# A transformer layer with a mixture of experts: the normalised rows of five layer norms are written by POOL instead of DVE

**Profiler page.** The page is one execution under the profiler, slowest core; times in us unless marked ns, Lnnn a source line. Parts: engine busy times, 40 slices in busy tenths (PEclk is TensorE's granted clock), DMA queues, the critical chain, the costliest instruction groups (busy, mean ns, idle before and its releaser), DMA issues.

```text
span 690.7 us, 11641 instructions
## 1 busy us (share of the span) xinstructions
PE 552.5 (80%) x3814; PEld 436.6 (63%) x3814; DVE 415.1 (60%) x913; ACT 272.7 (39%) x529; POOL 262.9 (38%) x253
## 2 busy tenths in 40 slices
PE   4668699688896988997979898578799999999500
PEld 4456466456675655764656564477699999899500
DVE  6856465384674875855858563356855557775533
ACT  2121244243451333532433445435456666565100
POOL 6734132251230331412307762133277124641473
PEclk9676799799998899997997855899999999999855
DMA  7286939388397485792965853333479668984242
GB/s 252 61 106 78 153 53 170 84 150 122 70 178 125 59 141 107 92 178 68 153 93 127 226 176 115 99 108 103 135 241 290 219 198 243 290 262 141 82 124 81
DMA packets 71896, 99.36 MB, mean 144 GB/s; under 512 B 8320, under 2 KB 51872, under 8 KB 71840
## 3 DMA queue, kind: packets, MB, share of 16 engines
q1 hardware_dynamic: 64928, 79.74, 52.7%
q0 software_dynamic: 6912, 18.88, 9.0%
HBM read 35.55 MB, written 37.75 MB: 106 GB/s over the span
## 4 chain that ended last, share of the span: by engine, by line
PE 52%; DMA 15%; DVE 15%; POOL 7%; issue 6%; ACT 3%; SPq 2%; DVEq 0%; POOLq 0%; ACTq 0%
PE bank L1364 12%; DMA qstack<-qlat_lo 10%; PE bank L1423 6%; PE bank L664 5%; PE bank L702 5%; PE bank L685 5%; PE bank L634 4%; PE bank L721 3%; DVE rowmax L942 3%; PE bank L1295 3%; DVE prod L923 2%; POOL xg_dram L1266 2%; PE bank L687 2%; PE bank L1384 2%; PE bank L666 2%
## 5 line engine op out<-in xcount | busy, mean ns | idle before, releaser
L942 DVE TENSOR_REDUCE rowmax<-bank 128x1 f32<-128x512 f32 (+3 forms) x176 | 108.7, 637 | 56.6 <-PE bank L666 56.2
L801 ACT ACTIVATE probs<-bank 128x512 f32<-128x512 f32 x160 | 93.1, 597 | 104.1 <-PE bank L687 102.4
L539 POOL TENSOR_TENSOR prod<-prod 128x512 f32<-128x512 f32 x28 | 35.1, 1272 | 183.2 <-DVE prod L923 183.2
L664 PE MATMUL bank<-kstack,qstack 96*128 96x512 f32 (+3 forms) x256 | 96.3, 421 | 7.1 <-DVE rowmax L942 6.4
L685 PE MATMUL bank<-qstack,kstack 97*128 97x512 f32 (+3 forms) x256 | 96.6, 429 | 4.4 <-DMA qstack<-rowmaxT 4.4
L1266 POOL DMA_INDIRECT xg_dram<-xrow,slot x64 | 64.1, 1001 | 61.6 <-DVE slot L1231 42.8
L1364 PE MATMUL bank<-wex,xb_hi 128*128 x384 | 72.1, 286 | 2.5 <-issue 2.4
L664 PEld LDWEIGHTS bank<-kstack,qstack 96*128 96x128 f32 x256 | 55.9, 221 | 27.6 <-DVE rowmax L942 16.9
L685 PEld LDWEIGHTS bank<-qstack,kstack 97*128 97x128 f32 x256 | 59.0, 230 | 8.1 <-DMA qstack<-rowmaxT 5.7
L1378 DVE TENSOR_TENSOR hs<-bank,hs 128x256 f32<-128x256 f32 x64 | 27.1, 423 | 58.9 <-ACT hs L1373 58.7
L1364 PEld LDWEIGHTS bank<-wex,xb_hi 128*128 128x128 f32 x384 | 60.0, 192 | 3.9 <-issue 3.4
(11 more groups left out here) (187 smaller groups left out, 1272.7 us busy)
## 6 DMA issues: line engine op xcount, KB each, us to landing
xg_dram<-zrow SPq DMA_DIRECT2D x48, 256.0 KB, 9.0
xg<-xg_dram SPq DMA_DIRECT2D x48, 256.0 KB, 3.2
y_dram<-ysb SPq DMA_DIRECT2D x48, 256.0 KB, 3.3
qstack<-qlat_hi SPq DMA_DIRECT2D x32, 256.0 KB, 7.8
kstack<-krope_hi SPq DMA_DIRECT2D x64, 128.0 KB, 5.0
wstage<-in_experts SPq DMA_DIRECT2D x18, 384.0 KB, 3.5
qstack<-qlat_lo SPq DMA_DIRECT2D x16, 256.0 KB, 9.3
kstack<-krope_lo SPq DMA_DIRECT2D x32, 128.0 KB, 4.6
```

Of the source, the lines that this page charges most:

```text
L664: nc.tensor.matmul(bank[:, col:col + width], qstack[g % NSTACK][0:96, h0 + h, i * P:(i + 1) * P], kstack[g % NSTACK][0:96, h0 + h, 0:width ...
L801: nc.scalar.activation(probs[:, k % P_SLOTS, :], st_banks[k % 3][:], ACT.Exp, scale=SCORE_SCALE).then_inc(st_exp, 1)
L942: nc.vector.tensor_reduce(rowmax[:, h0:h0 + heads, i], mx_banks[k % 2][:, 0:heads * width].rearrange("p (h w) -> p h w", h=heads), AX_X, A ...
```

**Timings so far.**

| | before |
|---|---|
| median of 3 runs (lowest to highest) | 693.39 us (692.47 to 695.42) |
| profiled execution, its time | 692.57 us |
| profiled execution, its span | 690.7 us |
| busy: TensorE | 552.5 us (80%) |
| busy: DVE | 415.1 us (60%) |
| busy: ScalarE | 272.7 us (39%) |
| busy: POOL | 262.9 us (38%) |
| chain that ended last: TensorE / DMA / DVE / POOL | 52% / 15% / 15% / 7% |

**Task.**

```python
h = tok_emb[tokens] + positions                  # (4, 512, 256)
h = h + attention(layernorm(h))                  # norm1
h = h + experts(layernorm(h))                    # tail
def layernorm(x):
    return (x - mean(x)) / sqrt(var(x) + 1e-5)
```

**Modification.** For norm1 of batches 2 and 3 and for the tail of batches 0, 1 and 2, the piece "xnorm" is done by POOL, at the same place of the list, with the same waits and the same operation; norm1 of batches 0 and 1 and the tail of batch 3 stay on DVE.

```diff
--- before.py
+++ after.py
@@ -889,20 +889,31 @@
                     dve.wait_ge(ln_stats, NT * m + i + 1)
                     nc.vector.bn_aggr(meanvar[:, i, :], stats[:, i, :]).then_inc(ln_aggr, 1)
 
-        def dve_xnorm(dve, kind, b):
+        def on_pool(kind, b):
+            return (kind, b) not in (("norm1", 0), ("norm1", 1), ("tail", B - 1))
+
+        def xnorm(eng, tensor_scalar, kind, b):
             m = norms.index((kind, b))
             rows = xn if kind == "norm1" else xrow[b % 2]
             if kind == "norm1" and b >= 1:
-                dve.wait_ge(filled, fills[("xT", b - 1, NC - 1)] + 1)
+                eng.wait_ge(filled, fills[("xT", b - 1, NC - 1)] + 1)
             if kind == "tail" and b >= 2:
-                dve.wait_ge(filled, fills[("x2T", b - 2, NC - 1)] + 1)
-                dve.wait_ge(x2_stored[b - 2], 16)
-                dve.wait_ge(xg_in[b - 2], 16 * NT * TOPK)
-            dve.wait_ge(ln_aggr, NT * (m + 1))
-            dve.wait_ge(ln_rstd, m + 1)
+                eng.wait_ge(filled, fills[("x2T", b - 2, NC - 1)] + 1)
+                eng.wait_ge(x2_stored[b - 2], 16)
+                eng.wait_ge(xg_in[b - 2], 16 * NT * TOPK)
+            eng.wait_ge(ln_aggr, NT * (m + 1))
+            eng.wait_ge(ln_rstd, m + 1)
             for i in range(NT):
-                nc.vector.tensor_scalar(rows[:, i, :], h_all[:, b * NT + i, :], meanvar[:, i, 0:1], rstd[:, i:i + 1],
+                tensor_scalar(rows[:, i, :], h_all[:, b * NT + i, :], meanvar[:, i, 0:1], rstd[:, i:i + 1],
                                         ALU.subtract, ALU.mult).then_inc(xn_ready, 1)
+
+        def pool_xnorm(pool, kind, b):
+            if on_pool(kind, b):
+                xnorm(pool, nc.gpsimd.tensor_scalar, kind, b)
+
+        def dve_xnorm(dve, kind, b):
+            if not on_pool(kind, b):
+                xnorm(dve, nc.vector.tensor_scalar, kind, b)
 
         def dve_xT(dve, b, c):
             if b >= 1:
@@ -1487,7 +1498,7 @@
             "sp": dict(kload=sp_kload, qload=sp_qload, maxT=sp_maxT, zero=sp_zero, xnorm=sp_xnorm, stage=sp_stage,
                        xload=sp_xload, down=sp_down, combine=sp_combine),
             "pool": dict(embed=pool_embed, stats=pool_stats, bias=pool_bias, rope_sum=pool_rope_sum,
-                         rope_parts=pool_rope_parts, scatter=pool_scatter, weights=pool_weights, gather=pool_gather_y),
+                         rope_parts=pool_rope_parts, xnorm=pool_xnorm, scatter=pool_scatter, weights=pool_weights, gather=pool_gather_y),
             "pe": dict(fold_values=pe_fold_values, fold_rest=pe_fold_rest, xT=pe_xT, rope=pe_rope, latq=pe_latq,
                        max=pe_max, maxT=pe_maxT, score=pe_score, values=pe_values, renorm=pe_renorm, yT=pe_yT,
                        vproj=pe_vproj, cproj=pe_cproj, x2T=pe_x2T, router=pe_router, pos=pe_pos, xcols=pe_xcols,
```

**Forecast.** The prediction took TensorE, working in one fixed order, to set the pace during attention. From 693.4 us it took 2 for norm1, added 1 for tails 0 and 1 and 5 for tail 2: 697.4 us, between 692.0 and 702.5.

**Effect.** Run time went up by 1.1%.

The changed kernel takes 699.77 us (median of 4 runs, 699.64 to 702.49) where the kernel before takes 692.93 us: the ratio is 1.0107, 95% interval 1.0064 to 1.0150, so it is slower by about 6.8 us (7.4 us by the ratio). The profiled execution took 699.64 us, its span is 697.8 us. TensorE's granted clock does not separate the two kernels: its mean was 0.867 to 0.876 in the runs of the changed kernel, 0.860 to 0.879 in 25 runs of the kernel before that were measured with the first experiments.

The account below looks back on a forecast made before the run.

Parts of the forecast that it names:

- The main term: Tail of batch 2: POOL's rows end at about 394.6 instead of 389.38, transposes and row of maxima 5 us later.
- The step that failed: Tails of batches 0 and 1: rows arrive as transposes start, SyncE up to 1.5 us later; 1 us loss together.
- The gain of 2 us for norm1: Norm1 of batches 2 and 3: transposes come half a group later, maxima on DVE sooner; 1 us gain each.

**Why the prediction was right on the time, and where its terms were off.**

The main cause of the measured loss, 1.07% or about 6.8 us: in the three tails POOL writes the normalised rows too late. A block, the four operations that write the rows of one norm, takes POOL 4.85 us where DVE needed about 1.4 us. It stands directly ahead of the transposes for which TensorE waits in its fixed order, and ahead of SyncE's DMA of the row of maxima; in the tail of batch 2 it also lies in a stretch in which POOL's operations already ran back to back. With only the tails of batches 0 and 1 on POOL the kernel lost 0.79% (0.48 to 1.11), with only the tail of batch 2 0.67% (0.30 to 1.05); with only the two norm1 blocks it gained 0.30% (from 0.68 gained to 0.07 lost). The three together make 1.16%, the whole change 1.07%.

Point by point:

- That the change would be slower, by 4 us, 0.6%: the direction was right, the size was short by 2.8 us. The measured time lies within the stated 692.0 to 702.5 us because that range is wide: one term alone was short by about 5 us.
- The main term, 5 us for the tail of batch 2, because POOL comes to its rows only behind four more scatters: right. The block began at 391.88 (predicted 391.18), and TensorE's two waits there, for the rows and then for the row of maxima, grew from 3.26 to 10.39 us; alone this block costs 4.7 us in the time (2.1 to 7.3). The prediction priced only TensorE's wait; that the later scatters also move it said, but put no price on it. They are part of a second limit. When the rows were moved ahead of the four scatters, they ended 3.1 us earlier, yet the stretch of the two groups of attention around them shrank by 0.7 us only and the kernel was no faster than the changed one (1.0111 against the kernel before, 1.0033 to 1.0189). When the transposes and the store were put later in the group, TensorE waited instead 8.42 us for ScalarE, which waited 11.09 us for expert weights, which could be loaded only when POOL had prepared earlier ones. In both of these kernels POOL came to its first weights directly behind its last scatter, so there its list is the limit. It was already so before: from 376 to 404 us of the kernel before POOL was busy 21.75 of 28 us, the rest is the gaps of about 0.30 us between its operations, and its first weights came at 407.31, directly behind the last scatter. In the changed kernel itself POOL stood idle 3.13 us ahead of its first weights at 415.08, for a cast of ScalarE that waited for its load: SyncE, held by the store of the late rows, had begun these loads at 397.87 instead of 390.51. So the late rows can reach the weights by two ways, POOL's list and SyncE's. In the eight kernels profiled, the next row of maxima came 9.5 to 10.5 us behind POOL's first weights. That is an agreement in times and not a proof for each of them: in the kernel before and in the changed kernel hardly any wait of TensorE for ScalarE shows in that stretch.
- The step that failed: about no loss on TensorE and 1 us in all for the tails of batches 0 and 1. It rested on 0.84 us for one operation, taken from an addition of the same shape; the operation took 1.22 us, so the rows came 1.5 us behind the transposes instead of level with them, and SyncE's DMAs ran about 3 us later against the row of maxima instead of up to 1.5 us. These two blocks alone cost 6.0 us of median (ratio 1.0079). At the tail of batch 0 TensorE's direct waits, 1.51 us for the rows and 0.79 us for the row of maxima, are 2.30 of the 3.11 us by which that group of attention was longer than with the rows written by DVE at nearly the same clock (0.89 and 0.88). What the later loads on SyncE add was not tried.
- The gain of 2 us for norm1: about right in the time (690.46 against 693.40 us with these two alone), though the interval reaches no gain, and for a larger reason than the 1.4 us given. On DVE one of the blocks ran 5.24 us beside POOL's work and made TensorE wait 3.19 us for the maxima behind it; on POOL the two groups of attention are 3.3 and 2.1 us shorter. Of that the executions measured keep 2 to 3 us, so part seems to be given back later; where was not settled.

The Trainium skill, SBUF — State Buffer, section "Who interferes with whom", says that GpSimd (POOL) uses DVE's second pair of memory ports, under an exclusive lock: a DVE operation in a mode that takes both pairs, which it says tensor_scalar can be, contends with GpSimd, and the second to issue blocks until the first is done. The trace agrees: the four operations of DVE's block of 5.24 us took 1.27, 1.36, 2.44 and 0.40 us, the first three beside POOL operations of 1.27, 1.32 and 2.40 us, the last beside none. Which mode they ran in, no run here shows.

**What to carry to other kernels.**

An engine that is idle 60% of the span can be full exactly where the work is to be put, as POOL was here (38% busy over the span, without a free stretch ahead of the rows of batch 2): read the busy share and the order of its list in that stretch, and price an operation by a row of the same operation on the same engine, not by its shape. Moving work to a slower engine can pay where its reader comes much later, as with norm1 here. It cost nearly the whole difference in duration, some 3 of 3.4 us, where the reader was next in an ordered list, as at the tail of batch 0; look at every queue that stands behind that reader. When a late result has two dependants, removing the wait of one can show the next limit and not the gain.

**What the runs showed of the hardware that was not expected.**

- On POOL the operation with one tensor and two scalars per partition took 1.22 us on 128x256 elements (1.21 to 1.24 us in its 20 executions), the addition of two tensors 0.84 us on average (median 0.73 us). DVE took 0.41 us for the first. The Trainium skill, GPSIMD Engine Reference, section "4.1 Engine selection", has it the other way round: about half of VectorE's (DVE's) speed for operations with two inputs, roughly line rate for one. The measurement differs, and it decides here.
- DVE's block and POOL's work lengthen each other. Besides the 5.24 us on DVE, POOL's own block took 5.65 us instead of 4.85 us where two subtractions of weights ran on DVE meanwhile.
- TensorE was granted half its full clock, the level of 1.2 GHz, from 392 to 429 us in the kernel before: the fall came behind its wait of 1.47 us, at the start of that of 1.79 us. In the changed kernel the fall came at 392 us as well, during its wait of 8.16 us, and the full clock, 2.4 GHz, was back from 419.5 to about 426 us.
